# Expert gates stored before the key pairs, and five down projections placed between the merges

**Profile.** The page is one execution under the profiler, slowest core; times in us unless marked ns, Lnnn a source line. Parts: engine busy times, 40 slices in busy tenths (PEclk is TensorE's granted clock), DMA queues, the critical chain, the costliest instruction groups (busy, mean ns, idle before and its releaser), DMA issues.

```text
span 143.5 us, 4652 instructions; the slowest of 8 cores (141.7 to 143.5 us)
## 1 busy us (share of the span) xinstructions
PE 110.7 (77%) x2023; PEld 68.6 (48%) x2052; DVE 97.8 (68%) x277; ACT 71.1 (50%) x128; POOL 11.8 (8%) x18
## 2 busy tenths in 40 slices
PE   0029699677798999999036477999999999999650
PEld 0027267223367333345036466857777777437410
DVE  0672269975969999999999381303359594998551
ACT  3069765999767666679800012022544563402340
POOL 3000000000000000000000000000050406170300
PEclk9999999999999999999755555589999999999997
DMA  3995000000000049999800000000000000000013
GB/s 103 192 291 181 0 2 0 0 7 0 0 0 5 23 112 217 226 215 224 183 5 5 5 5 0 5 0 5 5 5 5 5 5 0 5 0 0 0 42 104
DMA packets 4211, 7.82 MB, mean 55 GB/s; under 512 B 736, under 2 KB 3168, under 8 KB 3680
## 3 DMA queue, kind: packets, MB, share of 16 engines
q1 hardware_dynamic: 4192, 7.54, 21.9%
HBM read 6.94 MB, written 0.59 MB: 53 GB/s over the span
## 4 chain that ended last, share of the span: by engine, by line
PE 51%; DVE 15%; ACT 14%; issue 9%; POOL 4%; DMA 3%; POOLq 1%; SPq 0%; DVEq 0%; ACTq 0%
PE ps L904 20%; PE ps L1071 6%; PE ps L1041 5%; PE ps L1098 5%; PE ps L944 4%; PE ps L1086 3%; PE ps L909 3%; POOL orr L325 3%; PE ps L1019 3%; DMA xin<-in_x_dram 3%; DVE region_conv L605 2%; DVE region_conv L818 2%; ACT region_norm L380 2%; ACT region_conv L369 2%; DVE region_conv L813 1%
## 5 line engine op out<-in xcount | busy, mean ns | idle before, releaser
L944 PE MATMUL ps<-hid,wdown 128*128 128x512 f32 x36 | 18.5, 632 | 0.0
L605 DVE SCALAR_TENSOR_TENSOR region_conv<-ps,vecs,region_conv 128x506 f32<-128x506 f32 (+2 forms) x24 | 17.0, 737 | 1.2 <-ACT region_conv L363 1.2
L904 PE MATMUL ps<-xnT,wup 128*128 128x512 f32 x36 | 16.6, 614 | 0.0
L480 ACT ACTIVATE region_wu<-ps 128x384 f32<-128x384 f32 x8 | 3.9, 491 | 23.0 <-PE ps L1071 23.0
L395 ACT ACTIVATE hid<-ps 128x512 f32<-128x512 f32 x18 | 10.7, 597 | 5.2 <-PE ps L904 5.1
L904 PE MATMUL ps<-hn,wproj 128*128 128x512 f32 x24 | 11.6, 606 | 1.3 <-DVE hn L591 1.3
L323 POOL TENSOR_TENSOR omr<-oms,small 128x8 f32<-128x8 f32 x4 | 1.2, 295 | 116.7 <-DVE oms L804 116.7
L904 PEld LDWEIGHTS ps<-xnT,wup 128*128 128x128 f32 x36 | 5.5, 189 | 10.4 <-ACT hid L395 9.7
L794 DVE TENSOR_TENSOR inv_turned<-gdiag,ps 128x128 f32<-128x128 f32 x8 | 2.3, 283 | 11.9 <-PE ps L1086 11.9
L909 PE MATMUL ps<-cst,xn 128*128 128x128 f32 x8 | 2.1, 424 | 9.8 <-DVE xn L572 9.8
L1071 PE MATMUL ps<-region_norm,ttb 32*32 32x96 f32 x256 | 8.8, 288 | 0.3
(11 more groups left out here) (143 smaller groups left out, 219.4 us busy)
## 6 DMA issues: line engine op xcount, KB each, us to landing
gates<-scratch_gate_dram SPq DMA_DIRECT2D x4, 512.0 KB, 9.1
region_first<-scratch_gate_dram SPq DMA_DIRECT2D x4, 512.0 KB, 15.5
wup<-in_wup_dram SPq DMA_DIRECT2D x1, 576.0 KB, 7.5
wdown<-in_wdown_dram SPq DMA_DIRECT2D x1, 576.0 KB, 9.0
xin<-in_x_dram SPq DMA_DIRECT2D x2, 256.0 KB, 4.1
out_dram<-xin SPq DMA_DIRECT2D x2, 256.0 KB, 2.4
cst<-in_consts_dram SPq DMA_DIRECT2D x1, 416.0 KB, 5.4
hid<-in_wproj_dram SPq DMA_DIRECT2D x1, 388.0 KB, 5.6
```

What stands on the lines that cost most here:

```text
L605: ins = dve.scalar_tensor_tensor(out=to, in0=src, scalar=w, in1=to, op0=ALU.mult, op1=ALU.add)
L904: pe.matmul(bank(*job), lhs, rhs, start=True, stop=True).then_inc(filled(*job), 1)
L944: ins = pe.matmul(bank("yT", hf), wdown[:, m * P:(m + 1) * P], hid[:, n * HALF:(n + 1) * HALF], start=(m == 0), stop=(m == BLKS - 1))
```

**Old kernel.**

| | before |
|---|---|
| device time, median of 3 (lowest to highest) | 145.59 us (145.53 to 146.22) |
| the profiled execution: its own time, its span | 145.3 us, 143.5 us |
| spans of the 8 cores | 141.7 to 143.5 us |
| TensorE (PE) busy | 110.7 us, 77% |
| VectorE (DVE) busy | 97.8 us, 68% |
| ScalarE (ACT) busy | 71.1 us, 50% |
| GpSimd (POOL) busy | 11.8 us, 8% |
| chain of waits, shares | PE 51%, DVE 15%, ACT 14%, issue 9% |

**Task.**

```
xn  = layernorm(x)
# attention branch: gated delta rule, 4 heads, keys of 32, values of 64
h   = rmsnorm(layernorm(xn) * g + b)
q,k,v = silu(causal_conv(h @ W))            # 4 taps; q and k then l2-normalised
S   = S*exp(g_t); delta = (v - k S)*beta; S += k (x) delta; o = q S
enc = (rmsnorm(o) * silu(h @ Wg)) @ Wo
x2  = xn + enc
attn = gelu(layernorm(x2) @ W2 + b2) + x2
# expert branch: 2 shared and 16 routed experts of 64, the 4 best by router
gate = top4(softmax(xn @ router.T))
ffn  = shared(xn) + sum_e gate_e * gelu(xn @ up_e) @ down_e
out  = x + attn + ffn
```

**Modification.**

- `gateT`, the turning of the gates, goes before `pairs` in bank 4, in TensorE's list between `project(3)` and `sums_of("fromst")`, and its copy in ScalarE's list after `last_tap(2)`. The store follows it; the loads wait besides for the last of the pairs.
- VectorE's first four products go from behind `gdiag` to behind the turning of the inverse.
- `down(0)` to `down(3)` follow the four parts of `mergeX`, and `down(4)` the first part of `mergeZ`; `down(5)` to `down(8)` come in chunks 0 to 3, and chunks 4 to 7 have none.
- The first half's expert output is copied by ScalarE and turned by TensorE in chunk 4, and added by VectorE in chunk 5; it was done after the loop.

```diff
--- before.py
+++ after.py
@@ -56,7 +56,7 @@
 STEPS = [(hf, m) for hf in range(2) for m in range(BLKS)]
 ROUTED = [n for n, (hf, m) in enumerate(STEPS) if m]
 PRODUCTS_AT = [[10], [11], [12], [13], [14], [15], [16], [17]]
-DOWNS_AT = [[0, 1], [2], [3], [4], [5], [6], [7], [8]]
+DOWNS_AT = [[5], [6], [7], [8], [], [], [], []]
 GATES = BLKS - 1
 
 
@@ -74,9 +74,9 @@
                    (7, ("l2", 0, 1)), (5, ("l2", 1, 0)), (6, ("l2", 1, 1)), (4, ("sums",)), (7, ("decay", 0)),
                    (4, ("decay", 1)), (0, ("qkv", 3, 0)), (1, ("qkv", 3, 1)), (5, ("fromst", 0)), (6, ("fromst", 1))):
         put(b, *job)
+    put(4, "gateT")
     for q in range(PARTS):
         put(4 + q, "pairs", q)
-    put(4, "gateT")
     for n, (b2, hf) in enumerate(((0, 0), (0, 1), (1, 0), (1, 1))):
         put((4, 5, 0, 1)[n], "ogate", b2, hf)
     for q in range(PARTS):
@@ -295,6 +295,7 @@
             sp.wait_ge(*copied("gateT"))
             sp.dma_start(gate_scr.rearrange("e t n -> (e t) n"), gateT[:, :]).then_inc(gate_stored, 16)
             sp.wait_ge(gate_stored, 16)
+            sp.wait_ge(*full_of("pairs", PARTS - 1))
             lines = gate_scr.rearrange("e t n -> (e t n)").rearrange("(e h k n) -> e h k n", e=2, h=2, k=2)
             for hf in range(2):
                 for k in range(2):
@@ -450,6 +451,8 @@
             act.activation(esums[:, :], bank("sums")[:, 0:3 * NCH], ACT.Exp).then_inc(emptied("sums"), 1)
             exp_of("decay", decay)
             last_tap(2)
+            act.wait_ge(*full_of("gateT"))
+            act.activation(gateT[:, :], bank("gateT")[:, 0:P], ACT.Copy).then_inc(emptied("gateT"), 1)
             exp_of("fromst", fromst)
             last_tap(3)
             act.preload_act_table_set("gelu_and_others")
@@ -457,8 +460,6 @@
                 act.wait_ge(*copied("pairs", q))
                 act.activation(kp_c[:, :, 2 * q:2 * q + 2, 2 * C:3 * C], kp_c[:, :, 2 * q:2 * q + 2, 0:C], ACT.Copy) \
                     .then_inc(pt_again, 1)
-            act.wait_ge(*full_of("gateT"))
-            act.activation(gateT[:, :], bank("gateT")[:, 0:P], ACT.Copy).then_inc(emptied("gateT"), 1)
             for n in range(len(STEPS)):
                 gelu(n)
             act.preload_act_table_set("silu_and_others")
@@ -512,8 +513,9 @@
                     take_wu(c + 2)
                 if c >= 2 and c % 2 == 0:
                     square_o(c // 2 - 1)
+                if c == 4:
+                    take_yT(0)
             square_o(PARTS - 1)
-            take_yT(0)
 
             def take_h2T(e):
                 act.wait_ge(*full_of("h2T", e))
@@ -744,6 +746,18 @@
             dve.transpose(chunks(inv_turned[:, :]), chunks(ttb0[:, :])).then_inc(inv_turned_ready, 1)
 
 
+            def product(n):
+
+                if n in ROUTED:
+                    at_ = ROUTED.index(n)
+                    hf, m = STEPS[n]
+                    dve.wait_ge(gates_loaded[hf][(m - 1) // 4], 32)
+                    dve.wait_ge(*copied("up", n))
+                    h = hid[:, n * HALF:(n + 1) * HALF]
+                    dve.tensor_tensor(h, h, gates_of[hf][:, (m - 1) * HALF:m * HALF], ALU.mult).then_inc(hid_ready, 1)
+
+            for n in ROUTED[:4]:
+                product(n)
             f_col, e_col, end_col = (esums[:, k * NCH:(k + 1) * NCH] for k in range(3))
             dve.wait_ge(kq_ready[0], 2)
             dve.wait_ge(*full_of("ogate", 1, 1))
@@ -762,18 +776,6 @@
             dve.tensor_tensor(chunks(gdiag[:, :]), bc_last(e_col, KD), bc_mid(cst[:, C_DIAG:C_DIAG + C], NCH), ALU.mult) \
                 .then_inc(gdiag_ready, 1)
 
-            def product(n):
-
-                if n in ROUTED:
-                    at_ = ROUTED.index(n)
-                    hf, m = STEPS[n]
-                    dve.wait_ge(gates_loaded[hf][(m - 1) // 4], 32)
-                    dve.wait_ge(*copied("up", n))
-                    h = hid[:, n * HALF:(n + 1) * HALF]
-                    dve.tensor_tensor(h, h, gates_of[hf][:, (m - 1) * HALF:m * HALF], ALU.mult).then_inc(hid_ready, 1)
-
-            for n in ROUTED[:4]:
-                product(n)
             for q in range(PARTS):
                 dve.wait_ge(*full_of("mergeZ", q))
                 z = bank("mergeZ", q)[:, 0:P].rearrange("p (s c i) -> p s c i", s=SEQ, c=2)
@@ -870,6 +872,8 @@
             for c in range(NC_SEQ):
                 if c + 1 < NC_SEQ:
                     take_mq(c + 1)
+                if c == 5:
+                    add_ffn(0)
                 for n in PRODUCTS_AT[c]:
                     product(n)
                 if c >= 2 and c % 2 == 0:
@@ -880,7 +884,6 @@
             residual(0)
             out_turn(3)
             normalise2(0)
-            add_ffn(0)
             residual(1)
             normalise2(1)
             add_ffn(1)
@@ -1003,6 +1006,9 @@
             pe.wait_ge(*copied("columns"))
             sums_of("decay", C_LATER)
             project(3)
+            pe.wait_ge(gate_ready, 2)
+            room("gateT")
+            pe.transpose(bank("gateT")[:, 0:P], gfull, ident).then_inc(filled("gateT"), 1)
             sums_of("fromst", C_HEAD)
 
             for b2 in range(2):
@@ -1020,9 +1026,6 @@
                                             kq[r, :, s, c, :], start=True, stop=True, skip_group_check=True)
                 ins.then_inc(filled("pairs", q), 1)
             pe.wait_ge(ffn_loaded, 32)
-            pe.wait_ge(gate_ready, 2)
-            room("gateT")
-            pe.transpose(bank("gateT")[:, 0:P], gfull, ident).then_inc(filled("gateT"), 1)
             for n in range(len(STEPS)):
                 up(n)
             project(0, "ogate", W_G)
@@ -1047,12 +1050,15 @@
             hold()
             for q in range(PARTS):
                 merge("mergeX", q, C, lambda k, s, c: at4[k, s, c, :], lambda k, s, c: tt4[k, s, c, HB:C])
+                down(q)
             pe.wait_ge(inv_turned_ready, 1)
             hold()
             for q in range(PARTS):
                 pe.wait_ge(*copied("mergeX", q))
                 merge("mergeZ", q, HB, lambda k, s, c: inv4[k, s, c, :],
                       lambda k, s, c: mx_c[k, q, s, c % 2, :])
+                if q == 0:
+                    down(PARTS)
 
 
             ttb4 = by_seq(ttb[:, :])
@@ -1157,13 +1163,12 @@
                     solve(c + 2)
                 for n in DOWNS_AT[c]:
                     down(n)
+                if c == 4:
+                    turn_y(0)
                 if c == 6:
                     pe.wait_ge(weights_scaled, 2)
                     project_out(0)
-            for n in range(BLKS, BLKS + 5):
-                down(n)
-            turn_y(0)
-            for n in range(BLKS + 5, 2 * BLKS - 1):
+            for n in range(BLKS, 2 * BLKS - 1):
                 down(n)
             project_out(1)
             turn_h2(0)
```

**Predicted.** TensorE's stall and low clock were taken to bound the stretch from the pairs on: 3.2 plus 4.6 less 0.8 gains 7.0 us, less about 2 for the detour nets 5.0, from 145.6 to 140.5 us; range 137.5 to 143.5.

**Effect.** Change in run time: +3.0%.

The kernel became slower: 150.54 us as a median of four runs (149.15 to 151.36), against 145.74 us before (145.53 to 146.22). The ratio is 1.030, 95% interval 1.023 to 1.038. (All ratios here leave out executions in which one die of the chip ran slower than the other, and so can differ a little from the quotient of the medians.) The forecast was 140.5 us, faster.

What follows compares the result with a forecast made beforehand.

Steps and rivals of the forecast that it cites:

- the 7 us expected up to the first state move: End of pairs to first state move: 3.2 us from an earlier first solve plus 4.6 us after it, less 0.8.
- The gates stored early take the stall out of mergeX: In mergeX: gate loads begin about 3 us sooner, so the 5.47 us stop, taken for instruction fetch behind them, goes.
- The first solve starts near 79.2 us, when VectorE lets it: After the merges: the first solve waits for VectorE alone, starting near 79.2 instead of 82.40, a gain of 3.2 us.
- The clock stays up, and the first state move comes 7.0 us earlier: First solve to first move: clock gives back 0.64 us for each of three solves, about 0.4 for four shorter groups.
- Four VectorE products still hold TensorE, for 0.8 us: Ahead of the first mq: four products of 2.49 us still hold TensorE, priced as a loss of 0.8 us.
- Five downs between the merges are a gain: In the merges: five downs of 1.12 us space the fetches and keep TensorE busy, so the clock stays up.
- The ScalarE detour costs about 2 us: In chunk 4: the output's copy behind square_o(1) delays its turning, the next mq and out_turn(1) by about 2 us.
- The way to the slower side: Merges: fetch stall stays, low clock, four downs over 2 us each, detour costs 2 us; near 149 us, slower 0.06.

**Why the prediction was wrong.**

The main cause of the slowdown (150.54 us against 145.74) is the first half's expert output, which the change copies, turns and adds inside the chunk loop. ScalarE's copy of it stands behind the squares of chunks 2 and 3. TensorE waits 3.01 us for it ahead of the next state move, the clock falls to 0.50, and the step from the fourth to the fifth move grows from 3.89 to 6.93 us. With that output put back after the loop, and the rest of the change kept, the kernel took 145.30 us beside 146.44 us of the kernel before (ratio 0.989, interval 0.981 to 0.996). With the one copy moved ahead of the squares it took 144.86 us (0.983, interval 0.974 to 0.992). On the same chip a kernel that kept the copy behind the squares, with spare matmuls in the tail only, took 147.79 us (1.006, interval 1.002 to 1.011).

That turned the change into a loss. The forecast gain had failed before it already: most of the 7 us expected up to the first state move did not come.

Point by point:

- **The gates stored early take the stall out of mergeX (the first set of small merge matmuls).** Right in the main. The loads end before mergeX begins. With the gates moved alone the stall fell from 5.47 to 2.52 us on the slowest cores (medians 3.6 and 1.9), and that kernel gained 2.0% (143.56 us, interval 0.972 to 0.988). With the downs between the merges too, nothing of it is left in mergeX on any of the eight cores. But the 5.47 us that the sum started from was the longest of eight, the shortest was 2.24.
- **The first solve starts near 79.2 us, when VectorE lets it.** In part luck: 79.57 us on the slowest core, and 78.85 to 81.60 on the eight. It came directly behind TensorE's own last merge, which a stop of 0.84 us had held up, and not after a wait for VectorE.
- **The clock stays up, and the first state move comes 7.0 us earlier.** This is the step with the largest error. The move came at 93.85 us instead of 95.34 on the slowest cores, 1.5 us earlier, and by the medians of the eight cores only 0.2 us earlier (93.95, before 94.15). TensorE stopped for 0.84 us inside the second set of merges and for 2.27 us inside the first solve, with no load in flight. Between the two the clock fell to 0.50, and on the other seven cores it had fallen before their first solve. It stayed there from 82 to 93 us. From the first solve to the first move it took 14.3 us, where the sum allowed about 9. I had taken the stall for instructions held up behind the gate loads, and missed that it has a second part, which the loads do not make.
- **Four VectorE products still hold TensorE, for 0.8 us.** They did not: on the slowest core they ran from 80.9 to 83.4 us, and VectorE's next step began at 84.97, when TensorE's result was there.
- **Five downs between the merges are a gain.** None was seen: from mergeX to the first move it took 25.9 us with them and 25.2 without. They fill time in which TensorE would have stood still, but the loop gives nothing back for downs taken out of chunks 4 to 7. That second half was forecast and held: with the output back after the loop, the fourth to the seventh move took 12.5 us, before 12.55.
- **The ScalarE detour costs about 2 us.** The mechanism was right, the term mis-sized. From the fourth to the seventh move the kernel lost 3.1 us. With the wait filled by spare matmuls the same stretch took 14.2 us instead of 15.6, so of the 3.1 us about 1.4 are the low clock after the wait and 1.6 the wait itself, by the medians of the cores. And nearly all of it hangs on the place of one copy: with that ahead of the squares the stretch took 13.0 us.
- **A step that was missing: the tail.** Turning and downs taken out of the tail leave TensorE idle for 2.16 us ahead of project_out(1), the second half's output projection. On some cores the clock then falls, the group takes 3.67 us instead of 2.05, and the end of the core comes up to 2.55 us later. As the slowest core sets the time, one core in eight is enough: in the second profile of the same kernel seven cores kept 2.05 us and the eighth, with 3.64, was the slowest at 146.5 us. With the idle time filled by two spare matmuls all eight took 2.05 us, and the kernel took 147.79 us (ratio 1.006), where on two other chips it had 1.030 and 1.019 without.

The way to the slower side was named with the stall staying, the low clock in mergeX and downs of over 2 us each, near 149 us. It was not that one, though its time was near: the downs took 1.13 us each, and the low clock came at the end of the merges, in chunk 5 and in the tail. (The sum itself, 5.0 us off 145.6, gives 140.6 and not 140.5, which changes nothing.)

What stays open: how much of the ratio of the kernel after is owed to the clock of 0.81 in its up projections, which its profiles show on eight cores and that of the kernel before on four. An estimate from the medians of the profiles is about 1 us, or 0.7%: mergeX starts at 67.1 us in the kernel with the filled tail, at 1.00, and at 68.1 and 67.9 in the two profiles of the kernel after, at 0.81. On the chip where 1.00 was granted to four variants, the kernel after was not run.

**What to carry to other kernels.**

When a step is moved earlier in one engine's list, look at what stands before its producer in the other engine's list: here 2 us of squares that nobody waited for held up the state. On a kernel whose TensorE runs in short groups, price an idle time of 2 to 3 us at its length and the half-speed work after it, and ask of every job taken out of a tail what keeps the engine busy instead. An improvement made of several parts should be timed part by part: here one part gained 2.0%, and another turned the whole into a loss. And look at a stall on all cores before you price it: the 5.47 us of the slowest was 2.24 us on another.

**What was not expected of the hardware.**

**Instructions come in blocks, and small matmuls seem to outrun them.** The page of the profile counts 16 packets and 0.26 MB on the instruction queue, 16 KB a packet. In the kernel after, windows of half a microsecond show three of them, alone on the DMA engines:

```profile
76.00:76.50 0.50, 0.50 (x2) 0.00 (x0) 0.50 (x2) 0.00 (x0) 0.00 (x0) 1.00 0.12 33
79.50:80.00 0.50, 0.44 (x21) 0.49 (x25) 0.47 (x3) 0.00 (x0) 0.00 (x0) 1.00 0.16 33
83.50:84.00 0.50, 0.17 (x8) 0.28 (x13) 0.00 (x0) 0.16 (x1) 0.00 (x0) 0.50 0.15 33
```

They lie 3.5 to 4 us apart. With the gates moved alone, the merges use up 127 or 128 matmuls with their weight loads in about 1.9 us, and then stand still (2.52, 1.71, 1.52 us). TensorE went on 2.2 us after the first of these packets and 2.8 us after the second. That the stalls are waits for these packets is inferred from this rhythm; no run took it apart. The Trainium skill's page "Runtime: NRT & Kernel Launch", section "Instruction fetch mechanics", says that instructions are streamed in blocks of 16 KiB (256 instructions), the next one fetched while the current one is executed, and that the cost of a crossing is mostly hidden. The trace agrees on the block, and not on the cost here: 0.8 to 2.5 us a crossing in these stretches, if the stalls are such crossings.

**The same idle time does not always bring the clock down.** Ahead of project_out(1), after about 2.15 us of idle time, it fell on one core of eight in one profile of the kernel after and on three of six in the other. After 1.90 us it fell for a part of the group on the other two cores of that profile (2.69 and 2.86 us instead of 2.05) and on seven of eight with the wait in chunk 4 filled (2.47 to 2.72 us), and with the copy ahead of the squares on none of the four cores of die 0. After 1.47 us, with the output after the loop, it fell on none of eight.
